# Attention scores of two heads at once in 64-row halves of the array, with queries and keys in two fp32r parts

## The chip, the cores and the metric

The kernel runs on one core of a Trainium2 chip. The metric is the device time of one execution in microseconds (us): 1539.89 us, the median of 3 runs (1538.23 to 1540.67).

## The reference, cut to what matters

Two layers are computed one after the other on x of 4 x 1024 x 256 values. Each normalises x, computes a causal attention with 16 heads of 16 values, a gate from a feed-forward network, and adds their product to x:

```python
xn = _layernorm(x)
s = attn(xn, ...)                    # 16 heads of 16, 1024 positions, causal
g = _silu(ffn(xn, ...))
x = x + s * g
# attn:
scores = jnp.einsum('bhqd,bhkd->bhqk', q, k) * scale
scores = jnp.where(causal, scores, jnp.finfo(scores.dtype).min)
attn = jax.nn.softmax(scores, axis=-1)
out = jnp.einsum('bhqk,bhkd->bhqd', attn, v)
```

The first layer has weights rounded to -1, 0 and 1. The second has plain weights with biases and keeps the two largest of each four hidden values.

## The kernel before, in words

Each layer has two passes. The gate pass (`gate_pass`) goes over 8 blocks of 512 positions: normalise, turn, multiply by the weights, and write queries, keys and values to DRAM. The attention pass (`attention_pass`) then goes over 4 sequences (b) and 4 groups of four heads (g). Every engine has its own program in a fixed order, and semaphores hold them together.

Queries and keys must be more exact than one bf16 number. The gate pass therefore splits each into three bf16 parts: ScalarE writes the high part (`high_qk`, L588), VectorE the rest (`rest_qk`, L703 to L709), ScalarE the middle part (`middle_qk`, L594), and GpSimd (layer 0) or VectorE (layer 1) the low part (`low_qk`, L507). The attention pass loads six products of parts below each other: `PRODUCTS` is 96 rows of the contraction (`load_stack_piece`).

The attention of one group is 12 steps of 128 keys against up to 512 queries (`STEPS`); a step is 512 wide six times, and 384, 256 and 128 wide twice each. A step is two slots n of two heads each, so a group has 24 slots. In slot n TensorE does in this order: a small item if there is one (L1538 turns the maxima, L1548 is the output projection), the scores of slot n (E, L1633), in even slots the weighing of an earlier step's probabilities with the values (W, L1655, plain fp32, 17 columns for each head in strips of 32), and one tile of scores for the row maxima, 34 slots ahead (M, L1573, with the causal mask added by L1578). The 24 M tiles of a group have the same widths as its slots, and 16 of them lie on the diagonal. A pair of heads whose scores fit into one PSUM bank (256 wide or less) gets one bank, others two (`plan_banks`).

E and M load 32 columns of weights at a time: four matmuls in four 32-column strips of the array run side by side for one head, and then four for the other. The first 34 M tiles of each layer are done in the gate pass, at places listed in `EARLY`, with 128 columns of weights at once.

VectorE takes each row maximum from PSUM (L1443); the maximum goes, negated and in three bf16 parts, into three more rows of the queries (`take_max`, L1394, and `load_max`). ScalarE takes the exponential of E from PSUM (L1415). GpSimd masks the diagonal steps (L1347).

Of the kernel before, what the change touches and what calls it, by code (L numbers as in the profile page):

```python
# [29 lines left out]
P = 128  # L30
BANK = 512
# [13 lines left out]
SPLITS = 6  # L45
PRODUCTS = SPLITS * DH
MAXROWS = 3
Q_PARTS = (0, 0, 0, 1, 1, 2)
K_PARTS = (0, 1, 2, 0, 1, 0)
# [8 lines left out]
KEPT = 13312  # L58
STACK = HG * T * 2
GATE_0 = {"x_in": 65536, "xn": 69632, "xT_0_0": 73728, "xT_1_0": 77824, "xT_0_1": 81920, "xT_1_1": 86016, "w": 90112,  # L60
          "up": 96256, "act_gate": 108544, "hid": 112640, "hT0": 124928, "hT1": 137216, "sig": 149504, "down": 153600,
          "rest": 159744, "parts": 163840, "v_out": 176128, "g_out": 184832, "up_raw": 0, "down_raw": 25152, "heads_raw": 38016}
# [4 lines left out]
          "rest": 53248, "mag": 57344, "parts": 65536, "down0": 77824, "down1": 86016, "votes": 94208, "v_out": 98304,  # L67
# [288 lines left out]
def gate_pass(nc, place, layer, x_dram, g_dram, stack_dram, v_dram, begin, w_up_parts, w_down_parts, w_qkv_parts, kept,  # L356
# [20 lines left out]
    rest = place("rest", [P, 2, BANK], F32)  # L377
    parts = place("parts", [P, KI, 2, 3, BANK], BF16)
# [6 lines left out]
    else:  # L385
# [13 lines left out]
    qk_full, qk_high, rest_done, mid_done, qk_low = (  # L399
        sem("qk_full"), sem("qk_high"), sem("rest_done"), sem("mid_done"), sem("qk_low"))  # L400
# [48 lines left out]
    def sync(sp, heads_before, beside):  # L449
# [10 lines left out]
        def store_parts(k, c):  # L460
            sp.wait_ge(qk_low, qk_no(k, c, 1) + 1)
            sp.dma_start(stack_dram[k // 2, c, :, :, :, k % 2 * BANK:(k % 2 + 1) * BANK].rearrange("w q p t -> p w q t"),
                         parts[:, c]).then_inc(parts_stored[c], 16)
# [40 lines left out]
    def low_qk(ops, engine, k, c):  # L504
        for w in range(2):
            engine.wait_ge(mid_done, qk_no(k, c, w) + 1)
            ops.tensor_tensor(parts[:, c, w, 2], rest[:, w], parts[:, c, w, 1], ALU.subtract).then_inc(qk_low, 1)  # L507

    def gpsimd(pool, heads_before, late, beside):
# [5 lines left out]
        for k in range(BLOCKS):  # L515
            for half in range(2):
# [6 lines left out]
                for m in range(NCH):  # L523
# [4 lines left out]
                    if not sparse and m == 1:  # L528
                        low_qk(nc.gpsimd, pool, k, half)
# [21 lines left out]
    def scalar(act, heads_before, late, beside):  # L551
# [39 lines left out]
        def middle_qk(k, c):  # L591
            for w in range(2):
# [30 lines left out]
        for k in range(BLOCKS):  # L623
            for n, chunk in enumerate(SEQ):
# [9 lines left out]
                else:  # L634
# [7 lines left out]
                    if SEQ[n - 1][0] == "qk":  # L642
                        middle_qk(k, SEQ[n - 1][1])
# [41 lines left out]
    def vector(dve, late, beside):  # L685
# [10 lines left out]
        def rest_qk(k, c):  # L696
            for w in range(2):
                dve.wait_ge(qk_high, qk_no(k, c, w) + 1)
                after(dve, qk_low, qk_no(k, c, w) - 1)
                full, high = banks(k, ("qk", c))[:, w], parts[:, c, w, 0]  # L700
                if sparse:
                    at = (S_QB, S_KB)[w] + c
                    nc.vector.scalar_tensor_tensor(rest[:, w], full, small[:, at:at + 1], high, ALU.add,  # L703
# [1202 lines left out]
```

## Time and profile before

| what | us |
|---|---|
| median of 3 runs | 1539.89 |
| the profiled execution, own time | 1540.43 |
| its span in the profile | 1538.7 |
| gate pass of layer 0, about | 0 to 240 |
| attention of layer 0, about | 240 to 690 |
| gate pass of layer 1, about | 690 to 1080 |
| attention of layer 1, about | 1080 to 1538.7 |

Busy time is the time in which an engine ran at least one instruction, and a matmul's record includes the time that the result needs to leave the array. Records of successive matmuls therefore overlap: what one costs TensorE is read from start to start, or from the chain of waits, which counts each stretch of time once.

### The profile page before, as it was taken

How to read it: one execution, taken by the hardware profiler on the slowest of the kernel's cores; microseconds unless marked ns; L12 is line 12 of the kernel's file. 1: busy time of each engine (PE TensorE's matmuls, PEld its weight loads, DVE VectorE, ACT ScalarE, POOL GpSimd, SP SyncE). 2: the span in 40 equal slices, each digit the busy share in tenths (PEclk: the TensorE clock that was granted, in tenths of full speed). 3: DMA queues.
4: the chain of work that ended last, by engine and by line, in shares of the span. 5: the costliest groups of instructions: out<-in, count | busy, mean ns of one | idle time of the engine just before them, and what ended most of it. 6: DMA issues, size and time to landing. Idle time of an engine off the chain costs nothing.

```text
span 1538.7 us, 52067 instructions
## 1 busy us (share of the span) xinstructions
PE 1446.5 (94%) x22396; PEld 933.4 (61%) x22396; DVE 1260.5 (82%) x1937; ACT 937.5 (61%) x1358; POOL 477.3 (31%) x643
## 2 busy tenths in 40 slices
PE   5989999999999999889899999997999999999996
PEld 4877775455455455447788888885545545545543
DVE  7776757998988988847988888888898898898872
ACT  5555555776776776775344444441677677676675
POOL 1554551335334344351000000000233433434433
PEclk9999999999999999999999999997999999999998
DMA  3497731524425426023122212149441542542401
GB/s 125 147 199 169 189 109 43 124 49 126 117 46 138 105 61 183 7 71 117 35 83 84 70 63 84 64 69 162 93 109 46 138 106 53 139 97 57 116 4 56
DMA packets 119973, 148.21 MB, mean 96 GB/s; under 512 B 10720, under 2 KB 92768, under 8 KB 119392
## 3 DMA queue, kind: packets, MB, share of 16 engines
q1 hardware_dynamic: 119744, 144.88, 37.2%
q8 instruction: 177, 2.90, 0.9%
q14 instruction: 52, 0.43, 0.1%
HBM read 93.19 MB, written 50.86 MB: 94 GB/s over the span
## 4 chain that ended last, share of the span: by engine, by line
PE 77%; DVE 15%; issue 3%; ACT 3%; POOL 1%; DMA 0%; POOLq 0%; SPq 0%; DVEq 0%; ACTq 0%
PE ps L1573 15%; PE ps L1633 15%; PE ps L1655 15%; PE ps L852 11%; PE ps L888 8%; DVE max_in L1443 6%; PE ps L863 4%; PE ps L1548 3%; PE ps L874 2%; PE ps L1578 2%; ACT a_probs L1415 1%; DVE f_beats L729 1%; PE ps L1538 1%; DVE f_hT L501 1%; DVE f_hid L694 1%
## 5 line engine op out<-in xcount | busy, mean ns | idle before, releaser
L1443 DVE TENSOR_REDUCE max_in<-ps 128x2 f32<-128x1024 f32 (+3 forms) x768 | 700.8, 948 | 97.5 <-PE ps L1573 68.4
L1415 ACT ACTIVATE a_probs<-ps 128x1024 f32<-128x1024 f32 (+3 forms) x768 | 597.5, 810 | 241.5 <-PE ps L1633 238.8
L1573 PE MATMUL ps<-a_stack 96*32 96x512 bf16 (+5 forms) x5736 | 409.5, 327 | 29.6 <-DVE max_in L1443 23.8
L1633 PE MATMUL ps<-a_stack 99*32 99x512 bf16 (+3 forms) x6144 | 385.9, 326 | 7.3 <-issue 3.3
L1655 PE MATMUL ps<-a_probs,a_v 128*17 128x512 f32 (+3 forms) x3072 | 319.0, 487 | 6.2 <-POOL a_probs L1347 3.1
L1573 PEld LDWEIGHTS ps<-a_stack 96*32 96x32 bf16 (+1 forms) x5736 | 164.1, 96 | 233.9 <-DVE max_in L1443 95.0
L852 PE MATMUL ps<-f_xT,f_up 128*128 128x512 f32 x1120 | 279.9, 400 | 16.0 <-DVE f_hid L694 11.7
L1347 POOL TENSOR_SCALAR_AFFINE_SELECT a_probs<-a_probs 128x512 f32<-128x512 f32 x256 | 165.2, 646 | 360.0 <-ACT a_probs L1415 359.9
L852 PEld LDWEIGHTS ps<-f_xT,f_up 128*128 128x128 f32 x1120 | 207.9, 190 | 69.8 <-DVE f_hid L694 18.8
L1633 PEld LDWEIGHTS ps<-a_stack 99*32 99x32 bf16 x6144 | 123.4, 95 | 122.5 <-issue 34.9
L1578 PE MATMUL ps<-causal,ident_b 128*32 128x32 bf16 (+2 forms) x3820 | 187.0, 186 | 0.0
L888 PE MATMUL ps<-f_down,f_hT 128*128 128x256 f32 x1152 | 149.3, 290 | 2.2 <-DVE f_hT L501 2.2
L888 PEld LDWEIGHTS ps<-f_down,f_hT 128*128 128x128 f32 x1152 | 147.0, 197 | 5.1 <-DVE f_hT L501 2.7
L1578 PEld LDWEIGHTS ps<-causal,ident_b 128*32 128x32 bf16 (+1 forms) x3820 | 112.4, 96 | 47.1 <-issue 30.3
L563 ACT ACTIVATE f_act_gate<-ps 128x512 f32<-128x512 f32 x112 | 66.6, 595 | 95.0 <-PE ps L852 95.0
L1655 PEld LDWEIGHTS ps<-a_probs,a_v 128*17 128x17 f32 x3072 | 80.8, 97 | 64.7 <-issue 13.0
L493 POOL TENSOR_TENSOR rstd<-var_eps,minus_half 128x4 f32<-128x4 f32 x16 | 18.4, 1151 | 301.5 <-DVE var_eps L215 301.5
L694 DVE TENSOR_TENSOR f_hid<-ps,f_act_gate 128x512 f32<-128x512 f32 x112 | 76.9, 687 | 41.0 <-ACT f_act_gate L563 27.1
L569 ACT ACTIVATE f_mag<-f_hid 128x512 f32<-128x512 f32 x64 | 40.4, 631 | 109.3 <-DVE f_hid L694 94.3
L501 POOL TENSOR_TENSOR f_hT<-f_hid,f_hT 128x512 fp32r<-128x512 f32 x48 | 62.7, 1313 | 67.2 <-ACT f_hT L575 67.2
L863 PE MATMUL ps<-f_xT,f_w 128*128 128x512 f32 x320 | 81.8, 403 | 1.0 <-DVE f_w L194 1.0
L1315 POOL CAST max_parts<-max_tmp 128x32 bf16<-128x32 f32 x32 | 12.6, 393 | 195.7 <-DVE max_tmp L1454 195.7
(118 smaller groups left out, 1313.4 us busy)
## 6 DMA issues: line engine op xcount, KB each, us to landing
a_stack<-qk_parts SPq DMA_DIRECT2D x384, 128.0 KB
qk_parts<-f_parts SPq DMA_DIRECT2D x32, 768.0 KB, 6.1
values<-f_v_out SPq DMA_DIRECT2D x16, 544.0 KB, 4.3
a_v<-values SPq DMA_DIRECT2D x64, 136.0 KB, 2.5
gate<-f_g_out SPq DMA_DIRECT2D x16, 512.0 KB, 3.0
a_g_in<-gate SPq DMA_DIRECT2D x32, 256.0 KB, 4.3
f_x_in<-in_x SPq DMA_DIRECT2D x8, 512.0 KB, 6.8
a_x_old<-in_x SPq DMA_DIRECT2D x16, 256.0 KB, 3.1
```

The source lines that it names most:

```text
L501: ops.tensor_tensor(hT[1][:, half, m], hid[:, half, m], hT[0][:, half, m].bitcast(F32), ALU.subtract).then_inc(low_done, 1)
L694: nc.vector.tensor_tensor(out, full, gate, ALU.mult).then_inc(hid_done, 1)
L852: ins = nc.tensor.matmul(out, w_up_parts[wp][:, which, ki, half * NCH + m], xT[xp][k % 2][:, ki], start=(ki == 0 and c == 0), stop=(ki == ...
L863: ins = nc.tensor.matmul(out, w_qkv_parts[wp][:, w, ki, c * P:(c + 1) * P], xT[xp][k % 2][:, ki], start=(ki == 0 and n == 0), stop=(ki == ...
L888: ins = nc.tensor.matmul(ps_down[:, i // 2, (i % 2) * D:(i % 2 + 1) * D], hT[hp][:, half, m, i * P:(i + 1) * P], w_down_parts[wp][:, half ...
L1347: nc.gpsimd.affine_select(block_, block_, [[0, HG], [1, P]], ALU.is_ge, zero, base=0, channel_multiplier=-1).then_inc(masked, 1)
L1415: nc.scalar.activation(probs[:, at:at + 2, 0:w], pair_at(("E", no), w), ACT.Exp).then_inc(exp_done, 1)
L1443: nc.vector.tensor_reduce(max_in[:, gn % 2, piece, 2 * p:2 * p + 2, i], pair_at(("M", no), w), AX.X, ALU.max).then_inc(max_taken, 1)
L1573: ins = nc.tensor.matmul(out[c:c + strip], q_stack[g][0:PRODUCTS, head, i * P + c:i * P + c + strip], keys, start=True, stop=True)
L1578: ins = nc.tensor.matmul(out[c:c + strip, w - last:w], ident_b[:, c:c + strip], causal[:, c:c + VW] if corners else causal[:], start=False ...
L1633: ins = nc.tensor.matmul(out[c:c + VW], k_stack[g][0:PRODUCTS + MAXROWS, head, j * P + c:j * P + c + VW], q_stack[g][0:PRODUCTS + MAXROWS, ...
L1655: ins = nc.tensor.matmul(ps_pv[h * VW:h * VW + VC, q0 - t * BANK:q0 - t * BANK + w], v[b % 2][:, j, g * HG + h], probs[:, (s * HG + h) % R ...
```

## The change

- Queries and keys are kept in two fp32r parts in place of three bf16 parts. Three products of parts are left (high with high, high with low, low with high): `PRODUCTS` is 48 rows, and 51 with the maxima. `middle_qk` and `rest_qk` go; VectorE writes the low part straight from PSUM.
- Even heads of a group lie in partitions 0 to 50 of the stack, odd heads in 64 to 114. A score matmul uses all 128 columns of the array and 64 of its rows: one matmul for each head where there were four. Where the pair has two PSUM banks, its two heads lie in different halves of the rows. Where it has one bank, the pair is made of two heads of the same half (p and p + 2), one after the other.
- The causal mask is added by four bf16 matmuls for each diagonal tile, 128 and 64 columns of mask for each head, each in the 64 rows of its head's half, where there were four strips of 32 (or 128) columns for each head.
- The early M tiles of the gate pass have the same new form.
- The stack of a group is loaded in 12 pieces as before, with the rows of ones loaded for the first sequence only, from DRAM rows that the kernel writes itself. Constants and buffers move.

```diff
-SPLITS = 6
+SPLITS = 3
+HALF = P // 2
-Q_PARTS = (0, 0, 0, 1, 1, 2)
-K_PARTS = (0, 1, 2, 0, 1, 0)
+Q_PARTS = (0, 0, 1)
+K_PARTS = (0, 1, 0)
...
-    parts = place("parts", [P, KI, 2, 3, BANK], BF16)
+    parts = place("parts", [P, KI, 2, 2, BANK], F32R)
...
-        def middle_qk(k, c):
-            for w in range(2):
-                act.wait_ge(rest_done, qk_no(k, c, w) + 1)
-                nc.scalar.activation(parts[:, c, w, 1], rest[:, w], ACT.Copy).then_inc(mid_done, 1)
...
-    stack = [place(f"stack_{g}", [P, 2, HG, T], BF16) for g in range(GROUPS)]
+    stack = [place(f"stack_{g}", [P, 2, HG // 2, T], F32R) for g in range(GROUPS)]
...
+    def heads_at(item, p, w):
         banks, _ = plan[item]
+        if len(banks) == 1:
+            return [(p, j, ps[:, banks[0], j * w:(j + 1) * w]) for j in range(2)]
+        return [(e, p, ps[:, banks[e], 0:w]) for e in range(2)]
+    def rows(e, count):
+        return slice(e * HALF, e * HALF + count)
...
-        strip = P if no < AHEAD else VW
-        corners = diagonal and strip == VW and i > 0
-        for e in range(2):
-            head, out = 2 * p + e, head_at(("M", no), e, w)
-            for c in range(0, P, strip):
-                keys = keys_up_to(g, head, i * P + c + strip, piece, w) if corners else \
-                    k_stack[g][0:PRODUCTS, head, piece * BANK:piece * BANK + w]
-                ins = nc.tensor.matmul(out[c:c + strip], q_stack[g][0:PRODUCTS, head, i * P + c:i * P + c + strip], keys,
-                                       start=True, stop=True)
-            if diagonal:
-                last = VW if corners else P
-                for c in range(0, P, strip):
-                    ins = nc.tensor.matmul(out[c:c + strip, w - last:w], ident_b[:, c:c + strip],
-                                           causal[:, c:c + VW] if corners else causal[:], start=False,
-                                           stop=True, skip_group_check=True)
+        heads = heads_at(("M", no), p, w)
+        for e, at, out in heads:
+            ins = nc.tensor.matmul(out, q_stack[g][rows(e, PRODUCTS), at, i * P:(i + 1) * P],
+                                   k_stack[g][rows(e, PRODUCTS), at, piece * BANK:piece * BANK + w], start=True, stop=True)
+        if diagonal:
+            for half in range(2):
+                for e, _, out in heads:
+                    own = ident_b[rows(e, HALF), HALF * (e ^ half):HALF * (e ^ half) + P]
+                    ins = nc.tensor.matmul(out[:, w - P + half * HALF:w], own, causal[rows(e, HALF), 0:P - half * HALF],
+                                           start=False, stop=True, skip_group_check=True)
...
-            for e in range(2):
-                head, out = n % 2 * 2 + e, head_at(("E", no), e, w)
-                for c in range(0, P, VW):
-                    ins = nc.tensor.matmul(out[c:c + VW],
-                                           k_stack[g][0:PRODUCTS + MAXROWS, head, j * P + c:j * P + c + VW],
-                                           q_stack[g][0:PRODUCTS + MAXROWS, head, q0:q0 + w], start=True, stop=True)
+            for e, at, out in heads_at(("E", no), n % 2, w):
+                ins = nc.tensor.matmul(out, k_stack[g][rows(e, PRODUCTS + MAXROWS), at, j * P:(j + 1) * P],
+                                       q_stack[g][rows(e, PRODUCTS + MAXROWS), at, q0:q0 + w], start=True, stop=True)
```

## Rows read from the trace of the kernel before

**Rows 1.** The page's first part: busy us of each engine, share, instructions.
```profile
PE 1446.5 (94%) x22396; PEld 933.4 (61%) x22396; DVE 1260.5 (82%) x1937; ACT 937.5 (61%) x1358; POOL 477.3 (31%) x643
```
**Rows 2.** Busy time by stretch: single groups of heads, g = 1, g = 0, last.
```profile
core 0: us, PE busy (x) PEld busy (x) DVE busy (x) ACT busy (x) POOL busy (x), PEclk, DMA share, GB/s
261.00:287.60 26.60, 26.41 (x620) 13.08 (x624) 24.34 (x32) 19.92 (x27) 8.46 (x15) 1.00 0.48 113
...
341.20:371.20 30.00, 29.56 (x644) 15.82 (x640) 26.32 (x35) 20.31 (x27) 16.48 (x22) 1.00 0.46 115
...
654.40:684.00 29.60, 23.93 (x370) 11.67 (x362) 12.01 (x23) 24.54 (x34) 14.99 (x17) 0.96 0.12 41
```
**Rows 3.** The copy of the maxima, one for each group: count, first and last start.
```profile
L1394 ACT ACTIVATE maxT<-ps x32: 997/1001/1015, 221.1 to 1496.4; 12x1024 bf16<-12x1024 bf16 x32
```
**Rows 4.** Groups of instructions by form, 287.6 to 341.2: busy, mean ns, idle.
```profile
L1443 DVE TENSOR_REDUCE max_in<-ps 128x2 f32<-128x1024 f32 x25 | 30.2, 1222 | 4.1 <-PE ps L1573 3.7 <-PE ps L1578 0.2
L1415 ACT ACTIVATE a_probs<-ps 128x1024 f32<-128x1024 f32 x25 | 25.1, 1024 | 6.1 <-PE ps L1633 5.9
```
**Rows 5.** The chain of waits in order of time, 287 to 300: start, us, what.
```profile
by line: PE ps L1573 31.5%; PE ps L1655 31.3%; PE ps L1633 27.4%; DVE max_in L1443 6.9%; PE ps L1538 3.4%; PE ps L1578 3.1%; issue 1.8%
...
289.42 0.33 PE ps L1633 x8
289.76 0.86 PE ps L1655 x8
290.62 0.10 PE ps L1573 x3
290.72 0.02 PE ps L1578 x3
290.75 0.11 PE ps L1573 x3
290.86 0.02 PE ps L1578 x3
...
291.37 0.43 PE ps L1573 x8
291.80 0.43 PE ps L1633 x8
...
292.45 0.06 PE ps L1573 x4
292.51 0.06 PE ps L1578 x4
```
**Rows 6.** Timeline around one output projection, 346.5 to 349.9: start, us, engine, instructions.
```profile
346.79 0.23 PE L1578 MATMUL ps<-causal,ident_b 128*32 128x128 bf16 x4
346.94 1.00 PEld L1548 LDWEIGHTS ps<-a_wo,a_attn 128*128 128x128 f32 x8
346.95 1.21 PE L1548 MATMUL ps<-a_wo,a_attn 128*128 128x256 f32 x8
...
348.08 0.61 PE L1633 MATMUL ps<-a_stack 99*32 99x512 bf16 x8
```
**Rows 7.** Timeline of the gate pass of layer 1, 975 to 980.
```profile
974.69 2.92 PE L852 MATMUL ps<-f_xT,f_up 128*128 128x512 f32 x12
...
977.22 1.03 PEld L820 LDWEIGHTS ps<-consts,f_xn 128*128 128x128 f32 x8
...
978.24 1.96 PE L874 MATMUL ps<-f_w,f_xT 128*128 128x256 f32 x15
```
**Rows 8.** Timeline of one early M tile in the gate pass, 121 to 124.
```profile
121.15 0.39 PE L1573 MATMUL ps<-a_stack 96*128 96x512 bf16 x1
...
121.38 0.22 PE L1578 MATMUL ps<-causal,ident_b 128*128 128x128 bf16 x1
...
121.44 0.38 PE L1573 MATMUL ps<-a_stack 96*128 96x512 bf16 x1
```
**Rows 9.** Waits in the gate pass of layer 0, 38.5 to 231: us, times, longest.
```profile
PE ps L1573 <- DVE max_in L1443: 11.3, 9, 3.1
```
**Rows 10.** Groups that the change removes, whole execution.
```profile
L594 ACT ACTIVATE f_parts<-f_rest 128x512 bf16<-128x512 f32 x64 | 36.5, 619 | 3.7 <-DVE f_rest L706 3.7
```

More of the change, by code:

```diff
@@ L462, in store_parts @@
             sp.dma_start(stack_dram[k // 2, c, :, :, :, k % 2 * BANK:(k % 2 + 1) * BANK].rearrange("w q p t -> p w q t"),
[L463 removed]
+                         parts[:, c].bitcast(F32)).then_inc(parts_stored[c], 16)
         def store_v(k):
@@ L784, in vector @@
                     hidden(k, half, m)
-                    if sparse and m == 2:
-                        low_qk(nc.vector, dve, k, half)
                     if half == 0 and m == 2 and NCH == 3 and k < BLOCKS - 1:
@@ L835, in wait_taken @@
             if kind[0] == "qk":
-                pe.wait_ge(rest_done, qk_no(at, kind[1], bank) + 1)
+                pe.wait_ge(qk_low, qk_no(at, kind[1], bank) + 1)
             elif kind[0] == "v":
@@ L1204, in load_stack_piece, with stack_ready @@
                 sp.wait_ge(exp_done, slot_no(b - 1, g, SLOTS - 1) + 1)
-        if n == 2 * SPLITS:
-            sp.dma_start(k_stack[g][PRODUCTS:PRODUCTS + MAXROWS], ones_dram).then_inc(stack_loaded[g], 16)
+        if n == PIECE_LOADS:
+            if b == 0:
+                for e in range(2):
+                    at = e * HALF + PRODUCTS
+                    sp.dma_start(k_stack[g][at:at + MAXROWS].bitcast(F32), ones_dram).then_inc(stack_loaded[g], 16)
             return
-        near, far = n // 2, (n // 2 + SPLITS // 2) % SPLITS
-        to, w, s, which = ((q_stack[g], 0, near, Q_PARTS[near]), (k_stack[g], 1, far, K_PARTS[far]))[n % 2]
-        heads = slice(g % 2 * HG, g % 2 * HG + HG)
-        sp.dma_start(to[s * DH:(s + 1) * DH],
+        s, e, w = n // 4, (n // 2 + n % 2) % 2, n % 2
+        to, which = ((q_stack[g], Q_PARTS[s]), (k_stack[g], K_PARTS[s]))[w]
+        at, heads = e * HALF + s * DH, slice(g % 2 * HG + e, g % 2 * HG + HG, 2)
+        sp.dma_start(to[at:at + DH].bitcast(F32),
                      stack_dram[b, c, w, which].rearrange("(h d) t -> d h t", d=DH)[:, heads]).then_inc(stack_loaded[g], 16)
     def load_stack(sp, b, g):
-        for n in range(2 * SPLITS + 1):
+        for n in range(PIECE_LOADS + 1):
             load_stack_piece(sp, b, g, n)
+    def stack_ready(pe, b, g):
+        pe.wait_ge(stack_loaded[g], ((b + 1) * PIECE_LOADS + 2) * 16)
     def load_v_piece(sp, b, j):
@@ L1277, in sync @@
                     after(sp, exp_done, slot_no(b, g, n))
-                    if loads and n <= 2 * SPLITS:
+                    if loads and n < PIECE_LOADS + (to_b == 0):
                         load_stack_piece(sp, to_b, to_g, n)
@@ L1651, in weigh @@
                         gate.banks_free(pe, PV_BANK)
-                        nc.tensor.matmul(ps_pv, q_stack[0][0:PRODUCTS, 0, 0:P], k_stack[0][0:PRODUCTS, 0, 0:BANK],
+                        nc.tensor.matmul(ps_pv, q_stack[0][rows(0, PRODUCTS), 0, 0:P], k_stack[0][rows(0, PRODUCTS), 0, 0:BANK],
                                          start=True, stop=True)
@@ L1881, in laid_out @@
     return {
-        "x": f["L0_attn_x"].reshape(B * T, D), "consts": consts, "small": small, "ones": np.full((MAXROWS, HG * T), 0x3F80, np.uint16),
+        "x": f["L0_attn_x"].reshape(B * T, D), "consts": consts, "small": small,
         "a0_w": rows(thirds([f[f"L0_attn_w{n}"].T for n in "qkv"])), "a0_wo": rows(out_rows(f["L0_attn_wo"].T)),
```

100 lines of the change are left out of this document (49 added, 51 removed).

## The prediction

> **What bounds the kernel now.** I read the page's shares first: TensorE is busy 94% of the span, VectorE 82%, ScalarE 61% [rows 1]. A share does not say what bounds a stage, so I went to the stretches of single groups of heads. In a group without output projections TensorE is busy 26.41 of 26.60 us and VectorE 24.34; in a group with them (g = 0) the pair is 29.56 and 26.32 of 30.00 [rows 2]. Both are close to full, TensorE is the one without gaps. The chain of waits through such a stretch runs over TensorE's three large lines, M, W and E, with 6.9% on VectorE's maxima [rows 5]. So a microsecond taken from TensorE in a group is worth one only until VectorE's 24.3 us and its handovers bind, that is about 2 us; a microsecond added to TensorE costs one at once.
>
> How many groups this holds for: the copy of the maxima runs once for each of 32 groups, first at 221.1 and last at 1496.4 us [rows 3]. Its starts stand 26.6 to 30 us apart through the middle of a layer. The last group of a layer has no M tiles: there TensorE is busy 23.93 of 29.60 us and ScalarE 24.54, with holes in both [rows 2], and the first group waits for the gate pass. I count 28 groups, 14 in each layer, as bound by TensorE.
>
> **The change part by part, for one group.**
>
> *Scores, E and M together (48 items of two heads).* Before, from the chain: an item of 512 columns costs 0.43 us, one of 384 costs 0.33 [rows 5]. One of 256 is two heads at 0.10 and 0.11, so 0.22, and one of 128 is 0.12 (two at 0.06). With 24, 8, 8 and 8 of them: 10.3 + 2.6 + 1.8 + 1.0 = 15.7 us. After, an fp32r matmul of 512 columns costs 0.23 us: twelve take 2.92, less 0.39 for the last record, over eleven starts. An fp32 load of 128 columns of weights costs 0.12: eight take 1.03, less 0.19, over seven. Matmuls of 256 columns, each with such a load, stand 0.12 apart as well (1.96 less 0.28, over 14) [rows 7]. If the two halves of the rows run side by side, an item of 512 columns costs 0.23, one of 384 about 0.18, and the narrow ones, whose heads share a half and follow each other, 0.24, bound by the loads: 24 x 0.23 + 8 x 0.18 + 16 x 0.24 = 10.8 us. That is 4.9 us less. If the two loads of an item cannot run side by side, each of the 48 items costs 0.24: 11.5 us, 4.2 less. If the narrow items also overlap with their neighbours in the other half, about 1.5 us more goes. I take 10.8: the loads of four strips evidently fit into the 0.02 us of a mask today [rows 5], so loads into different parts of the array do run side by side there.
>
> *Mask (16 diagonal tiles).* Before: 28 heads at 0.02 us, and 4 (the 128-wide tile) at 0.06 [rows 5]: 0.8 us. After: four matmuls a tile with 128 columns of bf16 weights each. Such a load and a short matmul cost 0.06, from 121.38 to 121.44 [rows 8]. Eight tiles are narrow, all four in one half: 8 x 0.24 = 1.9. Eight are wide, two and two side by side: 8 x 0.12 = 1.0. The next fp32 load (0.12) is hidden by only 0.06 of mask: 16 x 0.06 = 1.0. Sum 3.9, so 3.1 more. If only streaming counts (128 and 64 columns at 0.05 and 0.03) it is 1.9; with no overlap in wide tiles 4.9. I take 3.9, since its price is from the nearest row.
>
> *Change of the array's shape.* All of E, M, the mask and W are in strips of 32 columns before, and nothing changes between them. The one thing in the attention pass that uses the array otherwise is the output projection, and it shows what a change of shape costs: from the last strips at 346.79 (0.05 us of streaming) to the first strips behind it at 348.08 are 1.24 us, for 8 matmuls of 256 columns at 0.115 to 0.12 = 0.92 to 0.95. So 0.3 us are lost at the two borders [rows 6], in which the loads of weights wait: the first load starts at 346.94, 0.15 after strips that need 0.05. I put it at 0.32. After the change E and M are 64 rows by 128 columns, while W and the turning of the maxima stay in strips: 12 + 1 times in and out for each group. That is 13 x 0.32 = 4.2 us, where there was nothing. Nothing hides it: TensorE has 0.2 us of gaps in a group [rows 2]. The trace shows this price between the full array and strips only. The bounds are 0 (no cost between half the rows and strips) and 13 x 0.32 + 12 x 0.12 = 5.6 (a second fp32 load, exposed too).
>
> The Trainium skill, page TensorEngine Tiling (Array Packing), section Key Properties, says that changing the tiling mode, and not only the tile, drains TensorE. By that rule the price holds for 64-row halves too; the borders of the projection agree with it, and no row shows the halves.
>
> *Sum for a group.* -4.9 + 3.1 + 4.2 = +2.4. A part of the 1.9 us that are no matmul time today (26.6 less 15.7, 0.8, W's 7.7 at 0.86 for 512 columns over 4608, and 0.44 for the maxima, 24.7) is waiting for VectorE, 6.9% of the chain; with a slower TensorE these waits shrink. I take 0.7 off: +1.7 us. Over 28 groups: +48 us.
>
> *Gate passes.* An early M tile now stands with another shape between full-array matmuls. Layer 0 has some 26 such places: 26 x 0.32 = 8 us; wide tiles save 0.2 for 34 tiles at most, masks cost 0.1, and TensorE already waits 11.3 us for the maxima at these places [rows 9], which can cover some: +6. Layer 1 has most of its early tiles in a row behind the last block, where VectorE's maxima set the pace: +1. ScalarE loses 64 middle parts of 0.62 us [rows 10], GpSimd or VectorE as many low parts; none is what TensorE waits for except in passing: -4. Sum +3.
>
> *DMA.* The stack is loaded in 12 pieces of the same size as before, the stores of parts grow by a third, rows of maxima double. All are issued a group or more ahead of use, and DMA engines are busy less than half of a group [rows 2]: nothing. The copy of the maxima writes twice the bytes from as many elements, and is not waited for: nothing. VectorE's maxima and ScalarE's exponentials keep their shapes (1.22 and 1.02 us for two heads of 512) [rows 4].
>
> The profiled execution took 1540.4 us, 0.5 above the median of the runs. 1540.4 + 48 + 3 = 1591.
>
> **The rivals.**
>
> *No price for the borders (faster).* If an array in 64-row halves and one in strips follow each other without a drain, TensorE needs 26.6 - 4.9 + 3.1 = 24.8 us or less in a group, VectorE needs 24.3, and with handovers a group takes about 25; a g = 0 group goes from 30.0 to about 27.5. The mean gain is 2, over 28 groups 56 us: 1485. For it: no row shows a border with halves of the rows. Against: the border between strips and the full array costs the same each time. It decides from 13 borders at under (4.9 - 3.1) / 13 = 0.14 us. 20%.
>
> *Borders cost, but masks and narrow items are cheap (faster or equal).* Masks at 1.9 and narrow items overlapping (-1.5): -6.4 + 1.1 + 4.2 = -1.1 for a group, -31 us in all: 1512. 8%.
>
> *The halves do not run side by side.* Then a wide item of 512 costs 0.46 and one of 384 about 0.36: E and M take 24 x 0.46 + 8 x 0.36 + 3.8 = 17.7, +2.0 where I have -4.9. That adds 6.9 x 28 = 193: 1784. Strips in different columns do run side by side today; of halves no row tells. 7%.
>
> The same page says, in Restrictions and Gotchas, that different row tiles cannot access one PSUM bank at the same time. The change keeps to it: two halves always write two banks.
>
> *fp32r slow at 128 columns.* Rows show 512 and 256 only. At four times the streaming, 0.21 in place of 0.12 for 32 matmuls of a group: +2.9, 81 us: 1672. 5%.
>
> **How the numbers follow.** My forecast, borders at about 0.32 us and halves side by side: 60%, 1591, with its own range 1550 to 1640 (masks from 1.9 to 4.9, second loads exposed or not). From 1485 with 20% and 1512 with 8% comes the lower end, 1487; the upper end, 1650, leaves out the halves that do not overlap and most of the slow fp32r. A change of 0.2% is about what a measurement of this kernel can tell from none. Faster: 0.20 + 0.06 + 0.01 = 0.27. Same: 0.04. Slower: 0.69.
>
> **What would show it.** Right: W (L1655) starts 0.1 us or more after the stream of E has ended, M's first load after W likewise; two fp32r score matmuls of a wide item start within 0.12 us of each other; groups of about 28.3 us for g = 1 to 3; VectorE's share falls below 80%. Wrong: groups of 25 us with VectorE at 97% (no border price); the second matmul of a wide item 0.23 us behind the first (no overlap); 128-column matmuls 0.2 us apart.

## The result, and the profile after

The changed kernel takes 1589.73 us, the median of 4 runs (1569.38 to 1592.12), against 1540.28 (1538.23 to 1542.6) for the kernel before: a ratio of 1.029, with a 95% interval of 1.020 to 1.038. It is slower, by 49.5 us. The profiled execution took 1591.92 us, its span is 1590.2.

The first lines of the page of after: busy us of each engine with its share and instructions, and the clock granted to TensorE in 40 slices (answers [rows 1]).

```profile
PE 1507.1 (95%) x11816; PEld 976.9 (61%) x11816; DVE 1233.0 (78%) x1909; ACT 907.0 (57%) x1294; POOL 439.8 (28%) x611
...
PEclk9999997999999999779999999996799999999999
```

TensorE has about half of the instructions and 60.6 us more busy time. VectorE, ScalarE and GpSimd lose 27.5, 30.5 and 37.5 us of busy time, and the kernel is slower all the same. Five slices of the clock stand at 6 or 7, all near the start or the end of an attention pass; in the same line of before it is one, at 7, where layer 1's attention begins.

Stretches of single groups after: g = 1, g = 2 and g = 0 of layer 0 in the steady middle, and then the first group of layer 0, the last group but one of layer 0, and the first group of layer 1. Columns as in [rows 2], which they answer.

```profile
270.20:298.20 28.00, 27.12 (x264) 13.96 (x264) 24.36 (x33) 20.10 (x28) 8.39 (x15) 1.00 0.55 105
298.20:325.70 27.50, 27.03 (x264) 13.95 (x264) 24.12 (x32) 19.84 (x27) 8.94 (x16) 1.00 0.39 93
353.00:384.30 31.30, 30.50 (x288) 17.09 (x288) 26.36 (x36) 20.22 (x28) 16.59 (x22) 1.00 0.47 109
221.90:270.20 48.30, 44.21 (x301) 28.93 (x301) 29.13 (x37) 22.95 (x32) 10.54 (x15) 0.72 0.17 57
643.60:683.30 39.70, 37.96 (x250) 18.60 (x254) 26.64 (x39) 23.31 (x29) 11.59 (x17) 0.66 0.01 2
1101.40:1140.90 39.50, 38.00 (x261) 24.35 (x261) 22.53 (x29) 17.97 (x24) 5.58 (x11) 0.70 0.44 90
```

The last three again, in the kernel before:

```profile
221.10:261.00 39.90, 35.81 (x555) 22.74 (x559) 28.58 (x38) 22.78 (x32) 10.97 (x16) 0.91 0.19 63
623.90:654.40 30.50, 25.93 (x572) 12.46 (x568) 25.76 (x38) 23.32 (x29) 11.36 (x17) 0.98 0.01 3
1071.70:1102.00 30.30, 28.81 (x522) 19.03 (x525) 22.05 (x29) 17.84 (x23) 5.56 (x11) 0.97 0.52 99
```

Two different things are to be seen. The groups in the steady middle run at full clock (1.00) and are about 1 us longer than in [rows 2]. The three others run at 0.66 to 0.72 of the clock and are 8.4, 9.2 and 9.2 us longer. Summed from the starts of the copies of the maxima (answers [rows 3]: 32 copies, 221.9 to 1547.9), the 51.5 us by which the span grew are these:

| where | us |
|---|---|
| until the first copy, mostly layer 0's gate pass | +0.8 |
| 27 groups in the steady parts, 0.85 each | +23.0 |
| three groups at a lowered clock (8.5, 9.3, 9.1) | +26.9 |
| last group of layer 0 and gate pass of layer 1 | +0.8 |

The chain of waits of after, 298.2 to 353.0, by line, and a part of it in order of time (start, us, what). L1621 is E, L1569 M, L1576 the mask, L1642 W, L1444 VectorE's maxima. It answers [rows 5].

```profile
by line: PE ps L1642 28.3%; PE ps L1569 22.4%; PE ps L1621 20.6%; DVE max_in L1444 19.1%; PE ps L1576 5.5%; issue 3.6%; DVE a_turned L1503 1.3%; DVE a_attn_raw L1510 1.1%; DVE a_inverse L1505 0.5%
...
298.29 0.43 PE ps L1621 x2
298.72 0.56 PE ps L1642 x8
299.28 0.43 PE ps L1569 x2
```

In the chain of before over the same work E has 29.1%, M 29.2% and VectorE's maxima 7.2%. E and M fell, and VectorE's share nearly tripled: TensorE is still the engine with the fewest gaps (0.5 to 0.9 us in a group), but much of the time it and VectorE hand the work to each other. The E item at 298.29 is a narrow one: two heads of 128 columns that share a half and follow each other, 0.05 us of streaming each, and it still takes 0.43 us up to the next stretch, that of W. The rest is its two loads and the border to W.

The timeline around one W, start, us, engine, instructions; it is the place where the price of a change of shape is read.

```profile
288.12 0.54 PE L1621 MATMUL ps<-a_stack 51*128 51x512 f32 x2
...
288.59 0.13 PEld L1642 LDWEIGHTS ps<-a_probs,a_v 128*17 128x17 f32 x8 [0.36 <-issue]
288.59 0.63 PE L1642 MATMUL ps<-a_probs,a_v 128*17 128x256 f32 x8
289.14 0.30 PEld L1569 LDWEIGHTS ps<-a_stack 48*128 48x128 f32 x2 [0.42 <-issue]
289.14 0.44 PE L1569 MATMUL ps<-a_stack 48*128 48x128 f32 x2
...
289.42 0.10 PEld L1576 LDWEIGHTS ps<-causal,ident_b 64*128 64x128 bf16 x1
...
289.43 0.18 PEld L1621 LDWEIGHTS ps<-a_stack 51*128 51x128 f32 x1
```

The second of the two E matmuls starts at 288.27 and streams 0.21 us, to 288.49; W's first load stands at 288.59, 0.10 later. W's last passes start at 288.84 and stream 0.21 us, to 289.05; M's load follows at 289.14, 0.09 later. Its weights need 0.12 before the first column runs. In and out: 0.10 + 0.09 + 0.12 = 0.31 us, with nothing beside it. This is one place. Measured from the end of E's stream to the start of M's, less W's own streaming, the traces show a mean of 0.34 us over the 23 W items from 282.8 to 336 us of e5 (0.33 to 0.35), of 0.24 over 23 in e3, and of 0.02 over 23 in e9; these runs are described below. These means are worked out from the ends of the records, which lie 0.16 to 0.17 us behind the end of the streaming on both sides of W.

The timeline of two wide items, E and M one behind the other:

```profile
296.58 0.19 PEld L1621 LDWEIGHTS ps<-a_stack 51*128 51x128 f32 x2
...
296.80 0.40 PE L1621 MATMUL ps<-a_stack 51*128 51x512 f32 x2
296.81 0.19 PEld L1569 LDWEIGHTS ps<-a_stack 48*128 48x128 f32 x2
...
297.04 0.40 PE L1569 MATMUL ps<-a_stack 48*128 48x512 f32 x2
```

Two matmuls of 0.40 us that end in 0.40 us, and the next pair 0.24 behind: the two halves of the rows, and the loads into them, run side by side.

### The profile page after: what moved, and what is told of

Read it like the earlier page. It is cut to its first block, busy times and chain, and to the rows that moved or that the text cites. A ratio compares the mean times of both kernels' runs of the same rounds, so it can differ in the third digit from the quotient of the medians.

```text
span 1590.2 us, 30725 instructions
## 1 busy us (share of the span) xinstructions
PE 1507.1 (95%) x11816; PEld 976.9 (61%) x11816; DVE 1233.0 (78%) x1909; ACT 907.0 (57%) x1294; POOL 439.8 (28%) x611
## 4 chain that ended last, share of the span: by engine, by line
PE 73%; DVE 18%; issue 3%; DMA 2%; ACT 2%; POOL 1%; SPq 1%; DVEq 0%; ACTq 0%; POOLq 0%
PE ps L1642 17%; PE ps L1569 13%; PE ps L1621 13%; PE ps L832 10%; DVE max_in L1444 9%; PE ps L868 8%; PE ps L843 4%; PE ps L1576 3%; PE ps L1549 2%; PE ps L854 2%; DVE f_beats L711 1%; DVE f_hid L678 1%; DVE f_hT L499 1%; ACT a_probs L1416 1%; DMA f_x_in<-in_x 1%
## 5 line engine op out<-in xcount | busy, mean ns | idle before, releaser
L1444 DVE TENSOR_REDUCE max_in<-ps 128x2 f32<-128x1024 f32 (+3 forms) x768 | 697.5, 947 | 145.3 <-PE ps L1569 72.5
L1569 PE MATMUL ps<-a_stack 48*128 48x512 f32 (+3 forms) x1536 | 391.7, 411 | 24.0 <-DVE max_in L1444 17.6
L1621 PE MATMUL ps<-a_stack 51*128 51x512 f32 (+3 forms) x1536 | 385.4, 412 | 14.4 <-DVE max_in L1444 10.6
L1569 PEld LDWEIGHTS ps<-a_stack 48*128 48x128 f32 x1536 | 203.6, 194 | 285.2 <-DVE max_in L1444 106.9
L1642 PE MATMUL ps<-a_probs,a_v 128*17 128x512 f32 (+3 forms) x3072 | 337.6, 513 | 3.0 <-POOL a_probs L1346 2.5
L1621 PEld LDWEIGHTS ps<-a_stack 51*128 51x128 f32 x1536 | 212.9, 194 | 72.1 <-issue 22.6
L1576 PE MATMUL ps<-causal,ident_b 64*128 64x128 bf16 (+1 forms) x2048 | 181.3, 213 | 0.0
L1576 PEld LDWEIGHTS ps<-causal,ident_b 64*128 64x128 bf16 x2048 | 102.1, 99 | 41.6 <-issue 27.7
L1642 PEld LDWEIGHTS ps<-a_probs,a_v 128*17 128x17 f32 x3072 | 51.5, 96 | 88.9 <-issue 64.7
L491 POOL TENSOR_TENSOR deviations<-deviations,constants 128x4 f32<-128x4 f32 x16 | 18.4, 1150 | 300.2 <-DVE deviations L215 300.2
L1503 DVE STREAM_TRANSPOSE a_turned<-ps 128x512 f32<-128x512 f32 x64 | 45.4, 709 | 33.9 <-PE ps L1642 33.0
```

Source lines behind the costliest of these rows:

```text
L1444: nc.vector.tensor_reduce(max_in[:, gn % 2, piece, head_numbers(("M", no), p), i], pair_at(("M", no), w), AX.X, ALU.max).then_inc(max_take ...
L1569: ins = nc.tensor.matmul(out, q_stack[g][rows(e, PRODUCTS), at, i * P:(i + 1) * P], k_stack[g][rows(e, PRODUCTS), at, piece * BANK:piece * ...
L1576: ins = nc.tensor.matmul(out[:, w - P + half * HALF:w], own, causal[rows(e, HALF), 0:P - half * HALF], start=False, stop=True, skip_group_ ...
L1621: ins = nc.tensor.matmul(out, k_stack[g][rows(e, PRODUCTS + MAXROWS), at, j * P:(j + 1) * P], q_stack[g][rows(e, PRODUCTS + MAXROWS), at, ...
L1642: ins = nc.tensor.matmul(ps_pv[h * VW:h * VW + VC, q0 - t * BANK:q0 - t * BANK + w], v[b % 2][:, j, g * HG + h], probs[:, (s * HG + h) % R ...
```

## The experiments

Each ran beside the kernel before on the same chip; ratios are against it, with the 95% interval. Times at 1.2 GHz are summed over the stretches of the granted clock in the profiled execution: 44 us before, 133 after. "A group" is one of g = 1 to 3 in the first layer, away from its ends: 26.7 us before, 27.5 after.

### Fewer borders: W of two steps at once (e1, e2)

```diff
-                    if s is not None and s >= 0:
-                        weigh(b, g, s)
-                    elif s is not None and bg >= 0:
-                        weigh(bg, gg, len(STEPS) + s)
+                    if s is not None and s % 2:
+                        for late in (s - 1, s):
+                            if s >= 0:
+                                weigh(b, g, late)
+                            elif bg >= 0:
+                                weigh(bg, gg, len(STEPS) + late)
```

In e1 this is put into the kernel after, in e2 into the kernel before.

> The changed kernel, with W done for two steps together in every fourth slot in place of one step in every second, so a group of heads has 6 places with W in place of 12; all matmuls are the same. Theory A (each change between the 64-row halves and the strips costs 0.32 us in and out): 6 x 0.32 = 1.9 us less for each of some 28 groups, 54 us less than the changed kernel, about 1536 us; steady groups of g = 2 fall from 27.6 to about 25.7 us. Rival B (the borders are free, the time went into masks and into stretches of low clock): no change beyond the scatter of the stretches, 1570 to 1590 us, steady groups stay at 27.2 to 27.6 us.

> The kernel before, with the same pairing of W. It has no change of shape between E, M and W, so both theories expect nothing or a little: 1538 to 1545 us. If it gains as much as the changed kernel does (over 20 us), the pairing helps by something other than the borders.

e1: 1722.28 us, ratio 1.122 (1.118 to 1.125). e2: 1603.14, ratio 1.044 (1.041 to 1.046). Both were missed by far, and where e1 was to be faster than the changed kernel, it is 133 us slower. The chain of e1, 300 to 314:

```profile
by line: PE ps L1642 31.8%; DVE max_in L1444 21.3%; PE ps L1621 15.0%; PE ps L1569 13.5%; ACT a_probs L1416 7.4%; DVE a_turned L1503 5.2%; PE ps L1576 3.1%; issue 2.3%; DVE a_inverse L1505 1.8%
...
303.62 1.20 PE ps L1642 x16
...
305.73 1.03 ACT a_probs L1416
```

The sixteen records of W in one piece keep E and M away from VectorE and ScalarE for over a microsecond, and TensorE then waits for their next results. In e2, where there is no border at all, a group takes some 2.6 us more (29.3 for 26.7), and TensorE waits 7.5 us for VectorE and ScalarE from 259 to 347 us, in three groups, where the kernel before waits 0.4 from 261 to 341. e1 was also at 1.2 GHz for 259 us, for the 133 of after. So e1 can't weigh the borders. What follows is only that this pairing does not merge them away cheaply.

### The borders in the kernel before, and without them (e3, e9)

e3 gives the kernel before the shape of the new one without its halves: E, M and the mask with 128 columns of bf16 weights at once, W still in strips.

```diff
-        strip = P if no < AHEAD else VW
+        strip = P
...
-                for c in range(0, P, VW):
-                    ins = nc.tensor.matmul(out[c:c + VW],
+                for c in range(0, P, P):
+                    ins = nc.tensor.matmul(out[c:c + P],
```

> The kernel before, with E, M and the mask done with 128 columns of weights at once (one matmul where there were four strips), still bf16, one head after the other and six products: the streaming is the same, only the shape and the form of the mask change. Theory A: 13 borders of 0.32 us (4.2 us) and 28 masks a group at 0.06 in place of 0.02 us (1.1 us), 5.3 us for each of 28 groups, about +150 us, 1690 us. Rival B (borders free): +1.1 us a group for masks, +30 us, 1570 us.

e3: 1595.55 us, ratio 1.039 (1.036 to 1.042). A group goes from 26.7 to between 28.7 and 29.0 us, and its gaps are gone:

```profile
289.00:317.90 28.90, 28.86 (x234) 11.60 (x232) 24.40 (x32) 20.39 (x26) 8.66 (x15) 1.00 0.35 86
```

The columns streamed through E and M take the same time as before, so the price is that of the borders and the masks: 3.6 us of own time (28.8 against the 25.2 of e6 below), where 13 x 0.22 = 2.8 of borders and the 1.1 that the expectation has for the masks, an estimate, make 3.9. The whole rose by 59.5 us, for 150 expected with borders at 0.32 and 30 with free ones: the kernel before had 1.5 us of waits in a group (26.7 less 25.2) that went, so only 2.1 of the 3.6 are left. The expectation also had the bf16 border too dear: in the trace of e3 it reads 0.095 us out of E, 0.015 for the exposed part of W's load and 0.107 into M, 0.22 in all against 0.31 for fp32 weights.

e9 is e3 with W taken off the strips too: one plain fp32 matmul with 128 columns in place of four with 17, on other data, and maxima over a part of the columns so that VectorE can't bind. Its output isn't the reference's.

```diff
-            for h in range(HG):
-                ins = nc.tensor.matmul(ps_pv[h * VW:h * VW + VC, q0 - t * BANK:q0 - t * BANK + w],
-                                       v[b % 2][:, j, g * HG + h], probs[:, (s * HG + h) % RP, 0:w],
-                                       start=first, stop=last)
+            ins = nc.tensor.matmul(ps_pv[:, q0 - t * BANK:q0 - t * BANK + w], probs[:, s * HG % RP, 0:P], probs[:, s * HG % RP, 0:w],
+                                   start=first, stop=last)
...
```

> The kernel before with full-array scores (as e3) and the lighter maxima (as e6), and with W as one fp32 matmul of the full array over the same columns (four passes, as W's strips together) in place of four strips: 12 of the 13 borders of a group are gone, the streaming stays. W weighs other data, so the output is not the reference's. In e3 a group of g = 1 to 3 takes 28.8 us with TensorE never idle. Theory A (a border in and out costs 0.22 us here, with bf16 weights): 12 x 0.22 = 2.6 us less, 26.2 us. Rival B (borders free, the form of the matmuls costs): 28.5 us or more.

e9: 1500.43 us, ratio 0.976 (0.972 to 0.979). One group:

```profile
273.90:300.10 26.20, 26.20 (x163) 14.94 (x161) 9.41 (x31) 19.98 (x27) 8.72 (x16) 1.00 0.41 95
```

26.2 us, as expected, TensorE busy all of it. Streams, E, M and masks are those of e3; W streams as many columns. The lighter maxima take nothing off here, since TensorE waited for nothing in e3 either (28.86 of 28.90 us busy). What went is 12 borders: 28.8 - 26.2 = 2.6 us, 0.22 each, the same number that the trace of e3 gives from start to start, and the same as the 0.24 less 0.02 over 23 W items above. It shows that the price of a border exists and that it can be read from such starts. The 1.0 us that e9 still has over e6 is left for the masks and the 13th border.

### TensorE's own time: light maxima (e5, e6), and no masks (e7, e10)

In e5 (after) and e6 (before) VectorE takes the maxima over 64 columns of each head only, so the number that is subtracted from a row of scores is no longer its maximum. The expectations say that the output is then not the reference's. That is too strong: a softmax comes out the same whatever number is subtracted from the row, as long as no exponential overflows, and on this input none does, so that the output stays the reference's, in e7 and e10 below too. What is given up is the guard against overflow.

```diff
-        ... pair_at(("M", no), w), AX.X,
+        ... pair_at(("M", no), w)[:, :, 0:P // 2], AX.X,
```

> The changed kernel, with VectorE's maxima taken over 64 columns of each head in place of all (the maxima and so the output are not the reference's); every matmul is the same. VectorE's work in a group falls from 24 to some 8 us, so a group's time is TensorE's own (or ScalarE's 20 us). Theory A, the forecast's sum (TensorE's own time rose by 2.4 us a group, part of it hidden by shorter waits): a group of g = 1 to 3 takes 27.1 us, hardly less than its 27.4 now. Rival D (TensorE's own time is no longer than before; the loss is waiting between TensorE and VectorE, 19% of the chain against 7%): it falls to 22 to 24 us, 100 us less in all.

> The kernel before with the same lighter maxima (not the reference's). Both theories: a group of g = 1 to 3 falls from 26.7 us to the 24.7 that its matmuls sum up to, some 50 us less in all, 1485 us. Beside the changed kernel's run it gives the difference of the two in TensorE's own time: +2.4 us a group by theory A, zero or below by rival D.

e5: 1539.7 us, ratio 1.001 (0.998 to 1.003). e6: 1486.16, ratio 0.966 (0.964 to 0.969). A group of e5, then one of e6:

```profile
282.80:309.30 26.50, 26.49 (x265) 13.80 (x266) 9.45 (x31) 19.83 (x27) 9.09 (x16) 1.00 0.45 96
```

```profile
276.60:301.90 25.30, 25.25 (x621) 14.87 (x616) 9.39 (x31) 19.72 (x28) 8.94 (x16) 1.00 0.50 102
```

With VectorE out of the way TensorE has no gaps in either, so these are its own times. Over the groups of g = 1 to 3 in the first layer the means are 26.6 and 25.2 (without one of 26.7 in e6, in which TensorE stood still for 1.4 us): the change adds 1.4 us of TensorE's own time to a group. Rival D, by which its own time gets no longer, falls. The two runs also give the waits: 26.7 - 25.2 = 1.5 us before, 27.5 - 26.6 = 0.9 after. So 1.4 more of work became 0.8 more of time in these groups.

e7 (after) leaves out the masks in the attention pass, so that scores above the diagonal count in the maxima; e10 is e7 with the light maxima of e5. In e7 the number subtracted is never below the row's maximum, so the guard against overflow stays; it can only be so far above it that the exponentials get too small.

```diff
-        if diagonal:
+        if diagonal and no < AHEAD:
```

> The changed kernel without the mask matmuls in all M tiles of the attention passes (the first 34 of each layer keep them; maxima are then over unmasked scores). Theory A (a mask costs what its form says): 3.9 us less TensorE work a group, so the group falls from 27.4 to VectorE's limit of about 25, -60 us. Rival D (TensorE waits for VectorE anyway): under 1 us a group, less than 30 us in all.

> The changed kernel with lighter maxima (e5) and without mask matmuls in the attention passes (e7): TensorE's own time without masks. e5 has 26.56 us for a group of g = 1 to 3. The forecast priced the masks at 3.9 us, which gives 22.7. The rival (their loads and streams run beside score matmuls in the other half, as the timeline shows at places): half of that, 24.6 us.

e7: 1549.68 us, ratio 1.006 (1.001 to 1.010), that is 40 us less than after. Its groups are 25.9 to 26.3, and VectorE is busy 24.0 to 24.7 of them; on its chain the maxima are first:

```profile
by line: DVE max_in L1444 36.8%; PE ps L1642 19.2%; PE ps L1569 14.9%; PE ps L1621 14.6%; issue 8.0%; DVE a_turned L1503 3.3%; PE ps L1539 2.1%; DVE a_attn_raw L1510 1.7%; DVE max_tmp L1452 0.5%; DVE a_inverse L1505 0.3%; DVE max_tmp L1455 
```

e7 alone can't price the masks, since VectorE took over. e10 does: 1449.63 us, ratio 0.943 (0.940 to 0.946), and a group of

```profile
276.80:300.50 23.70, 23.37 (x202) 10.78 (x200) 9.34 (x31) 19.41 (x28) 9.18 (x16) 1.00 0.57 110
```

23.6 on average where e5 has 26.6. The masks cost 3.0 us of TensorE's time in a group. The prediction has 3.9, and its lower bound 1.9. The kernel before without its masks was not run; the prediction's 0.8 us for them stays a reading of its trace.

### The two halves (e4)

Here both heads of every pair are taken from rows 0 to 63; the second head's scores aren't the reference's. All else, the count and shape of the matmuls too, stays.

```diff
-        for e, at, out in heads:
+        for _, at, out in heads:
+            e = 0
             ins = nc.tensor.matmul(out, q_stack[g][rows(e, PRODUCTS), at, i * P:(i + 1) * P],
...
```

(The same in the mask and in E.)

> The changed kernel, with both heads of every pair taken from rows 0 to 63 of the array (the second head's scores are computed from the first's partitions, so that part is not the reference's), so no two score matmuls can run side by side. Theory A (halves run side by side now): 24 items of 512 columns lose 0.23 us, 8 of 384 lose 0.18, the masks of 8 wide tiles 0.12, together 7.9 us for each of 28 groups: +220 us, about 1810 us. Rival C (halves hardly overlap now): within 40 us of the changed kernel.

e4: 2386.56 us, ratio 1.556 (1.550 to 1.561), far beyond every expectation. One group:

```profile
348.20:409.70 61.50, 61.50 (x265) 34.12 (x266) 25.86 (x32) 20.91 (x27) 8.86 (x15) 0.50 0.14 40
```

TensorE is busy without a gap and yet at half clock, 1.2 GHz, here and for 980 us in one stretch. So most groups of e4 can't be compared. Three groups of the second layer ran at full clock from end to end; here is the first of them, and below it the same group in e5:

```profile
1895.70:1931.30 35.60, 35.60 (x277) 20.95 (x277) 25.71 (x34) 20.36 (x26) 11.26 (x17) 1.00 0.35 91
```

```profile
1210.70:1239.00 28.30, 28.30 (x277) 15.38 (x277) 10.30 (x33) 20.01 (x28) 11.07 (x17) 1.00 0.54 116
```

TensorE is busy all of both, so these are its own times at one clock, and the lost overlap costs 7.3 us, for the 7.9 that the expectation has. The halves of the changed kernel do run side by side, which its own trace shows to 0.003 us; that they don't is a rival that falls.

### The lowered clock (e8, e11, e12)

e8 (after) puts full-array matmuls of other data beside the scores at the start of each layer's attention pass (20 of them) and in the last 34 slots of a layer (2 in each), into banks whose content is then overwritten.

```diff
+            if no + AHEAD >= ALL:
+                full = w_out_parts[0][:].rearrange("p c d -> p (c d)")
+                for _ in range(TAIL):
+                    nc.tensor.matmul(ps[:, plan["E", no][0][0], 0:BANK], full[:, 0:P], full, start=True, stop=True)
...
+                    if b == 0 and g == 0 and n <= 4:
...
+                        for _ in range(FILL):
+                            nc.tensor.matmul(ps_pv, full[:, 0:P], full, start=True, stop=True)
```

> The changed kernel with extra full-array matmuls (128 rows, 512 columns, results overwritten): 4 after each of the first 5 slots of a layer, and 2 ahead of E in the last 34 slots, where no M is left. They are pure extra work: 20 x 0.23 us for each layer's start and 68 x 0.23 for its end, 40 us in all if nothing hid them. Theory K (the stretches of 1.2 GHz at the start and end of each attention pass are 132 us in the changed kernel against 44 before, cost about 27 us, and follow from how little of the array the 64-row matmuls use): the stretches shrink to 50 us or less and the time falls by 10 to 30 us in spite of the work. Rival L (they come from the gaps alone, or their number is chance): as much at 1.2 GHz as now, and 5 to 40 us slower.

e8: 1618.05 us, ratio 1.052 (1.049 to 1.055). The first group, and the last but one of layer 0:

```profile
221.00:264.90 43.90, 40.66 (x322) 26.70 (x321) 28.58 (x37) 22.92 (x32) 10.60 (x15) 0.96 0.18 63
638.20:680.90 42.70, 40.91 (x254) 19.84 (x254) 28.47 (x44) 23.52 (x29) 12.21 (x17) 0.68 0.01 2
```

The first group got shorter by 4.4 us although it has 20 matmuls more, and its clock rose from 0.72 to 0.96: there the low clock did cost time. The other kept its low clock, and the filler's own time outweighs the gain. In all 70 us stand at 1.2 GHz, for 133, and the run is 28 us slower than after. Theory K expected 50 us at most and a gain, rival L no change at 1.2 GHz and a loss of 5 to 40 us; neither holds in full.

e11 (before) and e12 (after) change no work at all: in even slots M is issued ahead of W.

```diff
+                    if slot_no(b, g, n) + AHEAD < ALL:
+                        max_tile(pe, slot_no(b, g, n) + AHEAD)
                     s = weighed_at(n)
...
-                    if slot_no(b, g, n) + AHEAD < ALL:
-                        max_tile(pe, slot_no(b, g, n) + AHEAD)
```

> The kernel before with M ahead of W in even slots, same output. TensorE's own time is 25.1 us (e6) of 26.7, the rest is waiting for VectorE. If VectorE gets its tile before the long W, part of the 1.6 us goes: 0.5 us a group, 15 us in all, 1524 us. If the order makes no difference to the banks: 1535 to 1542 us. A later W can also hold up the exponentials' buffers: slower, as e2.

> The changed kernel with M ahead of W in even slots, same output and same number of borders. TensorE's own time is 26.56 us (e5) of 27.4, so at most 0.8 us a group can go: 0 to 20 us less than the changed kernel; theory A says that no order brings it below 26.56 us a group, so not below the kernel before.

e11: 1557.29 us, ratio 1.012 (1.009 to 1.016), slower where a gain was expected; a group is 27.0 to 27.9 for 26.7. e12: 1592.72 us, ratio 1.032 (1.026 to 1.038). Its groups are 0.6 longer as well (27.7 to 28.6), and the time is still close to that of after. In the profiled execution the reason is in the first group and in the last but one of layer 0:

```profile
221.00:261.00 40.00, 35.59 (x304) 23.46 (x301) 29.03 (x38) 22.56 (x32) 10.62 (x15) 0.91 0.20 69
...
641.40:674.70 33.30, 28.08 (x245) 13.39 (x245) 25.68 (x38) 23.39 (x29) 10.72 (x16) 0.90 0.01 2
```

40 us with clock 0.91 as in the kernel before, where after has 48.3 with 0.72; 33.3 with 0.90 for 39.7 with 0.66; and layer 1's first group 33.6 for 39.4. In all 56 us at 1.2 GHz for 133, and this execution took 1578.68, the fastest of e12's. With most of the low stretches gone these three groups lose 8.2 + 6.4 + 5.8 = 20.4 us of their 26.9. That the new order did it is not shown: e12's other executions have granted clocks of 0.949 to 0.974, and after's own reach 0.977 with the old order.

The changed kernel's own runs put the same price on it: granted clocks of 0.959, 0.960, 0.964 and 0.977 go with 1591.92, 1592.12, 1587.54 and 1569.38 us. From 0.959 to 0.977 are 0.018 x 2 x 1590 = 57 us less at half clock, and 22.5 us less time, 0.4 us for each.

Over all runs the two forms of the scores can nearly be told apart by the clock. The executions of the kernel before, e2, e3, e6, e9 and e11 have granted clocks of 0.982 to 0.993; those of after, e1, e5, e7, e10 and e12, with scores in 64-row halves, have 0.920 to 0.983 (e8, with its filler, 0.976 to 0.985). The low stretches come with the new forms, more or fewer from one execution to the next.

No version that takes the true row maxima was faster than the kernel before. Those that are have VectorE look at 64 columns of each head: e6 by 3.4% and e10 by 5.7% give up the guard against overflow, and e9, by 2.4%, computes something else.

## Why the prediction came out where it did

1591 was forecast and 1589.73 measured. The direction and the mechanism in the groups are right: TensorE stayed the bound, E and M got cheaper, borders and masks ate more than that. The size is right only by luck, since two errors cancel: the steady groups came out 25 us below the forecast (+23 for +48), and the clock, which the sum does not have, added 27.

- *Where it counts.* Right. 26 of the 27 steady groups are longer, by 0.4 to 1.4 us, and one is 0.8 shorter, where 28 were counted; TensorE has no gaps of weight in them, and VectorE's share fell below 80% (78%).
- *Borders.* Right in being and in size: 0.31 us read in the trace of after, for 0.32 forecast. That such a price exists is shown by e9, for bf16 at 0.22. The number for 13 of them, 4.2 us, is a reading of the trace and not an experiment of its own; with the mean over 23 places in e5, 0.34, it would be 4.4. The rule of the Trainium skill (TensorEngine Tiling (Array Packing), section Key Properties) that a change of tiling mode drains TensorE holds here between 64-row halves and strips too: of the 0.31 us, 0.10 and 0.09 are the two drains, and 0.12 is the load of weights that isn't done ahead over them.
- *E and M.* 10.8 us forecast, 4.9 less than before. Own time rose by 1.4 (e5, e6) = borders 4.2 + masks 2.2 (3.0 less the 0.8 read before) + E and M; these are then -5.0. It comes out by difference only. That the halves are worth it is shown by e4 at full clock: 7.3 us, for 7.9. Wide items cost 0.24 behind each other (0.23 forecast), and no 128-column matmul was slow.
- *Masks.* Over-sized: 3.0 us (e10), not 3.9. Probably the step that gave each fp32 load behind a mask 0.06 more was at fault: the timeline above has an E load at 289.43 beside the first of the masks. No run takes this step apart from the others. The 0.9 is most of the 1.0 by which the sum (+2.4) missed own time (+1.4).
- *Shorter waits for VectorE.* Forecast 0.7 less, measured 0.6 (1.5 before, 0.9 after). Right, though of the 1.9 us that were no matmul time in the forecast only 1.5 went with the lighter maxima of e6. It came so although VectorE has 19% of the chain now for 7.2%: the chain goes over whichever engine released the next step, and says who hands over, not how long TensorE stood still.
- *Sum for the groups.* Forecast +1.7 x 28 = +48; measured +0.85 over 27 = +23.0, half of it. Own time and waits account for 1.4 - 0.6 = +0.8 in a group of g = 1 to 3, so that these take 27.5 and not the 28.3 of the sign that was set; those of g = 0 got more (31.3 for 30.0).
- *Gates.* +3 forecast, +1.6 measured. TensorE's waits for the maxima in the gate pass of layer 0 fell from 11.3 us [rows 9] to 6.4, as the forecast allowed; ScalarE's and GpSimd's relief can't be told apart from it. *DMA:* nothing, as forecast.
- *The clock.* Missing altogether. The three groups in which it fell are 26.9 us longer; some 2.5 of that they would have got like the steady ones (0.85 each), and 20.4 are gone in the execution of e12 that mostly kept its clock. It could be asked from the trace of before: the same three groups had 0.91, 0.98 and 0.97 there. With the clock of before the changed kernel would take about 1592 - 27 + 2.5 = 1567, an estimate from the profiled execution; the forecast for that case was 1591.

Of the rivals, borders without a price fell by the trace and e9; masks and narrow items at a small cost fell by e5 and e6 (own time is 1.4 longer, where it has -1.1 in all), though e10 puts the masks midway between its 1.9 and the forecast's 3.9; halves not side by side and slow 128-column fp32r fell by the trace.

Open is what decides when the clock falls and whether it comes back. One fall can be placed: at 650 to 655 us TensorE waits 1.44 us for ScalarE,

```profile
650.26 0.84 PE L1642 MATMUL ps<-a_probs,a_v 128*17 128x384 f32 x8
652.54 0.49 PE L1569 MATMUL ps<-a_stack 48*128 48x512 f32 x2 [1.44 <-ACT a_probs L1416]
```

and at 654.1 the clock is halved. The kernel before has such gaps in the same place (TensorE busy 3.66 of 5.00 us from 630 to 635, clock 1.00) and either keeps its clock or has it back after 3.4 to 10.2 us; after stays low for 17 to 27 us in its long stretches. Gaps alone don't explain it. In e4 the clock fell at 1938.5 us after 70 us at full clock without any gap, stayed low for 116 us without a gap, came back at 2054.6, and did the same once more from 2133.1 to 2249.1:

```profile
1868.00:1938.00 70.00, 70.00 (x545) 40.83 (x544) 50.91 (x65) 39.73 (x52) 24.52 (x36) 1.00 0.41 104
1939.00:2054.00 115.00, 115.00 (x495) 64.34 (x493) 48.05 (x58) 38.70 (x48) 16.46 (x28) 0.50 0.11 30
```

Both returns stand right behind an output projection with the full array (2051.4 to 2053.9 us, and 2246.3 to 2248.8); the twelve of layer 0 from 473 to 1060 us brought nothing back. So what TensorE runs counts, and not only whether it runs; e4 changes only the place of the score matmuls in the rows and has far more at 1.2 GHz. What of it counts, the 64 rows, the fp32 loads or something else, no run shows: e3 and e9 keep the clock with bf16 scores on all 128 columns, but they differ in both.

## What to carry to other kernels

A matmul form that halves the streaming is worth less than its borders when another form must stand between its uses: count the changes of shape in a group and price each at the drains plus the exposed load of weights, here 0.22 us for bf16 and 0.31 for fp32, before counting columns. Look in the rows of the kernel before the change at the stretches whose granted clock is below 1.00, since a change of what TensorE runs there can turn a dip there into tens of microseconds. And where VectorE and ScalarE live from TensorE's results through few PSUM banks, work of TensorE that is only put together, with nothing added, can cost more than the borders it saves (2.6 us on a group of 26.7 in e2). The causal mask in the maxima costs 3.0 us of TensorE's time in a group here, and the softmax doesn't need it as long as the scores it hides are not far above the others: e7 was 40 us faster than after. The kernel before was not run without it.

## What the runs showed of the hardware

- TensorE can stay at 1.2 GHz while it is busy all the time. In e4 this lasted 980 us, of which TensorE was busy 978. It can also fall to it without a gap ahead, as e4's rows above show (70.00 of 70.00 us busy, then half clock). In the kernel after itself (columns as above):

```profile
251.00:261.00 10.00, 10.00 (x64) 6.06 (x56) 5.75 (x8) 4.29 (x6) 1.95 (x4) 0.50 0.00 0
...
660.00:670.00 10.00, 10.00 (x64) 5.89 (x64) 5.97 (x7) 4.36 (x6) 2.54 (x3) 0.50 0.01 2
```

The Trainium skill (TensorE: Matmul & The Clock Gate, section HAM oscillation) puts a half-rate clock down to idle gaps between matmuls. The fall at 654.1 us in the changed kernel does follow one, of 1.44 us. That it stayed down beside 10.00 of 10.00 us busy isn't covered by that, and the falls at 1938.5 and 2133.1 us of e4, with no gap ahead of them, go against it; the measurement decides.

- Loads of fp32 weights into two halves of the rows start 0.003 us apart and take no longer than one, so a pair of 128-column loads costs what a single one does.
- The border costs by what is loaded behind it: 0.22 us in and out with 128-column bf16 weights on one side (e3, e9), 0.31 with fp32 ones (after); both have about 0.1 us of drain each way.
